# Post-norm decoder layer on one core: a six-bank ring, evictions and norm scalings on ScalarE, norm chains in pieces, and self-attention's value products as three fp16 products

## The edit

- The ring has six banks instead of four; the scores have one slot of two banks instead of two such slots.
- The eviction of k, the middle eviction of the cross-attention's transposed probabilities, the squares of the RMS norm and all three layer norm scalings go from VectorE to ScalarE. A new last step of the norm chain works out -mean x rstd for it.
- The chains of the norms (statistics, sums, Newton steps) are cut into pieces that are spread over the step list, and ORDER is changed.
- v and the transposed probabilities are evicted to an fp32 tile (scaled by 16 and 64), copied from there to an fp16 high half by ScalarE, and GpSimd writes the fp16 low half. Each value product is three fp16 matmuls.
- Loads and stores of expert weights are issued from ScalarE's queue instead of SyncE's.

```diff
+PROB_S, VALUE_S = 64.0, 16.0
...
-ORDER = "g x0 x1 s0 z1 p0 s1 p1 t0 s2 p2 t1 m0 s3 r0 p3 a0 t2 r1 p4 t3 o0 m1 r2 p5 r3 a1 y0 o1".split()
+ORDER = "g x0 x1 s0 z1 p0 p1 s1 t0 p2 r0 s2 t1 m0 p3 r1 s3 a0 p4 t2 o0 r2 t3 m1 y0 r3 a1 p5 o1".split()
...
-LAYER = (". . . . . . . n1s . n1r . n1n . . . . tx0 . tx1 . . cq0 . cq1 . . cs00 . cs01 . cs02 . cs03 . cs10 . cs11 . ce0 cs12 . cs13 . "
...
+LAYER = (". . . . . . . n1s0 . n1s1 . n1a . n1r0 . n1r1 . n1r2 . n1n . . . tx0 . tx1 . . cq0 . cq1 . . cs00 . cs01 . cs02 . cs03 . cs10 . cs11 . ce0 cs12 . cs13 . "
...
-                    steps = steps[:9] + [("sr", T + 1)] + steps[9:]
+                    steps = steps[:6] + [("sr", T + 1, 0)] + steps[6:11] + [("sr", T + 1, 1)] + steps[11:16] + [("sr", T + 1, 2)] + steps[16:]
...
-def norm_scale(dve, buffers, src, dst, signal):
...
+def norm_scale(act, buffers, src, dst, signal):
...
-        dve.tensor_scalar(dst[:, t, :], src[:, t, :], ag[:, t, 0:1], rstd[:, t:t + 1], ALU.subtract,
-                          ALU.mult).then_inc(signal, 1)
+        act.activation(dst[:, t, :], src[:, t, :], ACT.Identity, bias=shift[:, t:t + 1], scale=rstd[:, t:t + 1]).then_inc(signal, 1)
...
+    if part == 2:
+        chain.then(dve.scalar_tensor_tensor(out=shift[:, :], in0=ag[:, :, 0], scalar=-1.0, in1=rstd[:, :], op0=ALU.mult, op1=ALU.mult))
...
-        self.ps = ctx.enter_context(nc.psum_tensor("ps_work", [P, SLOTS, 512], F32))
-        self.rw = Ring(sem, "work", SLOTS)
...
+    def use_banks(self, nc, ctx, sem, name, slots):
+        self.slots = slots
+        self.ps = ctx.enter_context(nc.psum_tensor(f"ps_{name}", [P, slots, 512], F32))
+        self.rw = Ring(sem, name, slots)
...
-    if kind == "n1n":
-        norm_scale(dve, c.ln, y1, y1, c.s_x1)
...
-    if kind == "ca" and step[3] == 1:
-        t = step[2]
-        dve.wait_ge(*rw.full(use))
-        dve.tensor_copy(c.pT[:, t % 2, 4:8, :], at.rearrange("p (n t) -> p n t", n=4)).then_inc(drained, 1)
...
+    if kind == "n1n":
+        y1 = c.xy[:, T % 3, :, :]
+        act.wait_ge(c.s_chain, (2 * T + 1) * LN_STEPS)
+        norm_scale(act, c.ln, y1, y1, c.s_x1)
+    if kind == "n2n":
+        act.wait_ge(c.s_chain, (2 * T + 2) * LN_STEPS)
+        norm_scale(act, c.ln, c.xy[:, T % 3, :, :], c.x2, c.s_x2)
...
-    if kind == "ca" and step[3] != 1:
+    if kind == "ca":
...
-        v = sb("v_and_one", [P, 2, H, DH + 1])
+        v = sb("v_and_one_split", [P, 2, 2, H, DH + 1], F16)
+        v32 = sb("v_to_split", [P, 8, DH])
...
-        pT = sb("probs_transposed", [P, H, SEG])
+        pT = sb("probs_transposed_split", [P, 2, H, SEG], F16)
+        p32 = sb("probs_to_split", [P, 2, 4, SEG])
...
+        c.use_banks(nc, ctx, sem, "work", 6)
+        rw = c.rw
+        ps_s = ctx.enter_context(nc.psum_tensor("ps_s", [P, 2, 512], F32))
+
+        rs = Ring(sem, "score", 1)
...
+            pool.memset(v[:, :, 0, :, DH:DH + 1], VALUE_S).then_inc(s_static, 1)
+            pool.memset(v[:, :, 1, :, DH:DH + 1], 0.0).then_inc(s_static, 1)
...
+                elif kind == "p":
+                    n, k = step[1:]
+                    pool.wait_ge(s_v32, n * 2 + k - 3)
+                    half = slice(8 * (k - 4), 8 * (k - 4) + 8)
+                    pool.tensor_tensor(v[:, n % 2, 1, half, 0:DH], v32[:, :, :], v[:, n % 2, 0, half, 0:DH], ALU.subtract
+                                       ).then_inc(s_vlo, 1)
+                elif kind == "t":
+                    s, k = step[1:]
+                    four = slice(4 * k, 4 * k + 4)
+                    pool.wait_ge(s_p32, s * 4 + k + 1)
+                    pool.tensor_tensor(pT[:, 1, four, :], p32[:, k % 2, :, :], pT[:, 0, four, :], ALU.subtract).then_inc(s_plo, 1)
...
-                        pe.matmul(ps_s[:, k % 2, z, 0:2 * NK], identb[:, :], cmask[:, :, :], start=True, stop=False)
+                        pe.matmul(ps_s[:, z, 0:2 * NK], identb[:, :], cmask[:, :, :], start=True, stop=False)
...
-                            ins = pe.matmul(out[h][:, j * (DH + 1):(j + 1) * (DH + 1)], pT[:, head, :], v[:, s % 2, head, :],
-                                            start=False, stop=(j == 3))
-                        ins.then_inc(rw.filled[(use + h) % SLOTS], 1)
+                            for z, (zp, zv) in enumerate(PASSES):
+                                ins = pe.matmul(out[h][:, j * (DH + 1):(j + 1) * (DH + 1)], pT[:, zp, head, :], v[:, s % 2, zv, head, :],
+                                                start=False, stop=(j == 3 and z == 2))
+                        ins.then_inc(rw.filled[(use + h) % c.slots], 1)
...
-                if kind == "ss":
-                    T, b = step[1:]
-                    n = T * NB + b
-                    if b == 0:
-                        dve.wait_ge(x_in[T % 3], (T // 3 + 1) * 16)
-                    if n > 0:
-                        dve.wait_ge(s_sq, n)
-                    dve.tensor_tensor_reduce(square[:, :], c.xy[:, T % 3, b, :], c.xy[:, T % 3, b, :], 1.0 / D, 0.0,
-                                             ALU.mult, ALU.add, ms[:, n:n + 1]).then_inc(s_sq, 1)
...
+                    rms.then(dve.tensor_scalar(rstd_v[:, own], rstd[:, own], VALUE_S, None, ALU.mult))
...
-                if kind == "r" and step[2] % 2 == 1:
-                    n, k = step[1:]
-                    dve.wait_ge(*rw.full(use))
-                    dve.tensor_copy(kt[:, n % 2, 2 * (k - 1):2 * (k - 1) + 4, 0:SEG], at.rearrange("p (j t) -> p j t", j=4)
-                                    ).then_inc(drained, 1)
...
+                if kind == "ss":
+                    T, b = step[1:]
+                    n = T * NB + b
+                    if b == 0:
+                        act.wait_ge(x_in[T % 3], (T // 3 + 1) * 16)
+                    if n > 0:
+                        act.wait_ge(s_sq, n)
+                    act.activation(square[:, :], c.xy[:, T % 3, b, :], ACT.Square, scale=float(D) ** -0.5,
+                                   accum_out=ms[:, n:n + 1]).then_inc(s_sq, 1)
...
-                    act.activation(v[:, n % 2, 8 * (k - 4):8 * (k - 4) + 8, 0:DH], at.rearrange("p (h d) -> p h d", h=8), ACT.Copy,
-                                   scale=rstd[:, n:n + 1]).then_inc(drained, 1)
+                    if n * 2 + k > 4:
+                        act.wait_ge(s_vlo, n * 2 + k - 4)
+                    act.activation(v32[:, :, :], at.rearrange("p (h d) -> p h d", h=8), ACT.Copy,
+                                   scale=rstd_v[:, n:n + 1]).then_inc(drained, 1)
+                    act.wait_ge(*rw.done(use))
+                    act.activation(v[:, n % 2, 0, 8 * (k - 4):8 * (k - 4) + 8, 0:DH], v32[:, :, :], ACT.Copy).then_inc(s_v32, 1)
+                if kind == "r" and step[2] % 2 == 1:
+                    n, k = step[1:]
+                    act.wait_ge(*rw.full(use))
+                    act.copy(kt[:, n % 2, 2 * (k - 1):2 * (k - 1) + 4, 0:SEG], at.rearrange("p (j t) -> p j t", j=4)).then_inc(drained, 1)
...
-                    act.copy(pmT[:, k, :], at[:, 0:P]).then_inc(drained, 1)
+                    act.activation(pmT[:, k, :], at[:, 0:P], ACT.Copy, scale=PROB_S).then_inc(drained, 1)
                 if kind == "t":
                     s, k = step[1:]
                     act.wait_ge(*rw.full(use))
-                    act.copy(pT[:, 4 * k:4 * k + 4, :], at.rearrange("p (h t) -> p h t", h=4)).then_inc(drained, 1)
+                    if 4 * s + k >= 2:
+                        act.wait_ge(s_plo, 4 * s + k - 1)
+                    act.activation(p32[:, k % 2, :, :], at.rearrange("p (h t) -> p h t", h=4), ACT.Copy, scale=PROB_S).then_inc(drained, 1)
+                    act.wait_ge(*rw.done(use))
+                    act.activation(pT[:, 0, 4 * k:4 * k + 4, :], p32[:, k % 2, :, :], ACT.Copy).then_inc(s_p32, 1)
...
-                if kind == "fn":
-                    g, h = step[1:]
-                    if g * GT + h > 0:
-                        dve.wait_ge(s_out, 16 * (g * GT + h))
-                    norm_scale(dve, ln_final, acc[:, NB * h:NB * h + NB, :], fin, s_fin)
...
+                if kind == "fn":
+                    g, h = step[1:]
+                    T = g * GT + h
+                    act.wait_ge(s_final, FINAL[g, h])
+                    if T > 0:
+                        act.wait_ge(s_out, 16 * T)
+                    norm_scale(act, ln_final, acc[:, NB * h:NB * h + NB, :], fin, s_fin)
```

More of the change, by code:

```diff
@@ L102, in cross_steps @@
             yield None
-        elif step[0] == "n" or step[0] == "r" or step in ("ck", "cv", "cr", "re"):
+        elif step[0] == "n":
+            yield (step[:3], T) + tuple(int(k) for k in step[3:])
+        elif step[0] == "r" or step in ("ck", "cv", "cr", "re"):
             yield (step, T)
@@ L127, in attention_steps @@
     for step in segment_steps(-1):
-        work += [("sr", 0), step] if step[0] == "gain" else [step]
+        work += [("sr", 0, 0), ("sr", 0, 1), ("sr", 0, 2), step] if step[0] == "gain" else [step]
     for T in range(TILES):
@@ L263 @@
```

(59 more changed lines are left out.)

129 lines of the change are left out of this document (58 added, 71 removed).

## The computation

```python
# self-attention, 16 heads of 64, causal within segments of 128 tokens
x = seq * rsqrt(mean(seq * seq) + RMS_EPS) * g
q, k, v = split(x @ w_qkv.T); q, k = rope(q), rope(k)
k = concatenate([pmk, k]); v = concatenate([pmv, v])     # 16 memory tokens per head
attn = softmax(where(mask, q @ k.T * scale, -1e30))
out = (attn @ v) @ w_out.T
# cross-attention, 16 heads of 16, over 77 context tokens, with biases
# mixture of experts: softmax router, top 2 of 8, silu(x@w_gate) * (x@w_up) @ w_down, and a shared expert
x = layernorm(x + self_attention(x))
x = layernorm(x + cross_attention(x, ctx))
x = layernorm(x + experts(x))
```

## Baseline

| | before |
|---|---|
| time, median of 3 (range) | 1734.45 us (1732.0 to 1735.6) |
| profiled execution: time, span | 1737.07 us, 1735.2 us |
| busy TensorE / weight loads | 1524.7 / 1100.0 us |
| busy VectorE / ScalarE / GpSimd | 1032.2 / 681.6 / 467.1 us |
| granted TensorE clock, mean | 0.953 of full speed |
| rotary sum on GpSimd, 128x512 fp32, 128 times | 1286 ns each |
| exponentials of one head on ScalarE, 128x144, 512 times | 382 ns each |
| row minimum of four heads' scores on VectorE, 128 times | 752 ns each |

### Its profile

How to read it: one execution, slowest core, us unless ns; L and a number is a source line. 1 busy time by engine, 2 the same in 40 slices (tenths; PEclk the granted TensorE clock), 3 DMA queues, 4 the chain that set the end, 5 groups by cost and what they waited for, 6 DMA issues and landing times. The chain is left out here.

```text
span 1735.2 us, 29697 instructions
## 1 busy us (share of the span) xinstructions
PE 1524.7 (88%) x10360; PEld 1100.0 (63%) x10360; DVE 1032.2 (59%) x2751; ACT 681.6 (39%) x1597; POOL 467.1 (27%) x440
## 2 busy tenths in 40 slices
PE   4999989899989989988998899999659889999975
PEld 1666666567656656756665576677436767766743
DVE  5666656666666566567656565665236454466566
ACT  3444434344443444333434444343214344444411
POOL 1222322232332223222312322231145024041060
PEclk9999999999999999998999999999789999999988
DMA  6071001000100110010001001000391145254241
GB/s 193 1 253 37 19 19 59 19 19 19 62 19 19 42 54 19 19 61 19 19 19 60 19 19 63 19 10 12 120 333 55 61 150 162 87 163 141 89 131 49
DMA packets 99740, 118.57 MB, mean 68 GB/s; under 512 B 15895, under 2 KB 88132, under 8 KB 99601
## 3 DMA queue, kind: packets, MB, share of 16 engines
q1 hardware_dynamic: 91824, 96.75, 17.5%
q0 software_dynamic: 6144, 16.79, 3.1%
q10 hardware_dynamic: 1632, 3.15, 0.5%
HBM read 64.62 MB, written 52.04 MB: 67 GB/s over the span
## 5 line engine op out<-in xcount | busy, mean ns | idle before, releaser
L1097 PE MATMUL ps_work<-w_qkv_split,x_transposed_split 128*128 128x512 f16 x1152 | 293.7, 393 | 20.5 <-DVE x_transposed_split L1220 8.7
L1040 POOL TENSOR_TENSOR roped<-rot_cos,rot_sin 128x512 f32<-128x512 f32 x128 | 164.6, 1286 | 528.1 <-DVE rot_sin L1241 527.5
L1331 ACT ACTIVATE probs<-ps_s,score_bias 128x144 f32<-128x144 f32 x512 | 152.9, 382 | 315.8 <-DVE score_bias L1250 315.4
L1097 PEld LDWEIGHTS ps_work<-w_qkv_split,x_transposed_split 128*128 128x128 f16 x1152 | 110.9, 101 | 140.5 <-issue 37.6
L1145 PEld LDWEIGHTS ps_work<-v_and_one,probs_transposed 128*128 128x128 f32 x1024 | 121.2, 194 | 22.0 <-issue 22.0
L1238 DVE TENSOR_TENSOR rot_cos<-ps_work,rope_scaled 128x512 f32<-128x512 f32 x128 | 88.1, 688 | 74.7 <-PE ps_work L1097 70.7
L1145 PE MATMUL ps_work<-v_and_one,probs_transposed 128*128 128x65 f32 x1024 | 130.1, 281 | 0.0
L521 POOL TENSOR_TENSOR x_scores<-x_scores,x_max 128x1232 f32<-128x1232 f32 x32 | 72.3, 2260 | 213.7 <-DVE x_max L698 213.7
L1604 DVE SCALAR_TENSOR_TENSOR silu_gate<-ps_m,silu_gate 128x352 f32<-128x352 f32 (+2 forms) x102 | 57.3, 561 | 121.8 <-PE ps_m L1568 67.1
L1504 POOL DMA_INDIRECT x_scores<-values_by_expert,pair_place x64 | 62.9, 983 | 177.2 <-DMA values_by_expert<-pairs_out 125.8
L1250 DVE TENSOR_REDUCE score_bias<-ps_s 128x4 f32<-128x576 f32 x128 | 96.2, 752 | 20.0 <-PE ps_s L1119 18.1
(11 more groups left out here) (195 smaller groups left out, 2990.3 us busy)
## 6 DMA issues: line engine op xcount, KB each, us to landing
expert_split<-expert_weights_split SPq DMA_DIRECT2D x27, 384.0 KB, 2.7
tokens_by_expert<-zero_rows SPq DMA_DIRECT2D x2, 4992.0 KB, 25.4
x_then_y<-tokens_by_expert SPq DMA_DIRECT2D x78, 128.0 KB
values_by_expert<-pairs_out SPq DMA_DIRECT2D x78, 128.0 KB, 1.8
x_then_y<-in_x SPq DMA_DIRECT2D x8, 512.0 KB, 4.5
x_rows<-x_heads_then_x SPq DMA_DIRECT2D x8, 512.0 KB, 2.9
x_split_rows<-x_transposed_split SPq DMA_DIRECT2D x8, 512.0 KB, 3.0
x_split_loaded<-x_split_rows SPq DMA_DIRECT2D x8, 512.0 KB, 6.9
```

Source lines behind the costliest of these rows:

```text
L1040: pool.tensor_tensor(roped[:, k, :, :].rearrange("p h (s j) -> p s h j", s=2), rot_a[:, k % 2, :].rearrange("p (s h j) -> p s h j", s=2, h=8),
L1097: ins = pe.matmul(at, xT[:, zx, h, :], wqkv[:, zw, h, ch * 512:(ch + 1) * 512], start=(h == 0 and z == 0), stop=(h == KD - 1 and z == 2))
L1331: ins = act.activation(prob[:, 4 * k + h, :], ps_s[:, k % 2, h % 2, (h // 2) * NK:(h // 2 + 1) * NK], ACT.Exp, bias=nm[:, 4 * k + h:4 * k ...
```

## Forecast, written ahead of the run

TensorE was taken to set the pace in the attention stage, with the expert stage barely changed: 1734 - 30 (value products) - 50 (idle time) + 20 (new waits) = 1674 us, 1625 to 1730 in 8 of 10 cases.

## Measured

Change in run time: +0.89%.

The changed kernel takes 1749.39 us (median of 7 runs, 1743.21 to 1757.12) against 1733.79 us (median of 7, 1731.56 to 1736.12) before: a ratio of 1.0089, 95% interval 1.0063 to 1.0115. It is slower by about 15 us. The profiled execution has a span of 1747.6 us.

A forecast was written before the change was run, and what follows sets the result against it.

The forecast's parts named there:

- Three make 171 ns, 58 ns less than now, and 512 of them save 30 us.: Attention value products: three fp16 matmuls, each bound by a 57 ns weight load, replace one 229 ns fp32 product, saving 30 us.
- The alternative that the prediction named: Attention value products: if the weight load does not bind, a quarter of 109 ns per matmul saves up to 75 us.
- I give back half, 50 us: Attention stage: banks, k's copy, squares and norm scalings off VectorE, and split norm chains remove half of TensorE's 100 us idle.
- I charge 20 us of new waits: Attention stage: halves passing through ScalarE twice and GpSimd once, plus the single score slot, add 20 us.
- The strongest way to the other side: Attention stage: one score slot and GpSimd's queue behind ScalarE's cost over 3 us per segment, ending at 1755 us; slower 0.13.
- The chance given to a slower kernel: Whole kernel: probability 0.13 that the change makes it slower, against 0.84 faster and 0.03 within 0.2%.

## Looking back

### Why the prediction was wrong

**The main cause.** The three fp16 products need halves that are not there in time. For each four heads' probabilities ScalarE passes over the data twice (0.60 and 0.63 us) and GpSimd once (1.17 us), one behind the other, in queues that work in order. With that path cut for the probabilities alone (ScalarE writes the high half in one pass, the low half is a tile of zeros) and the same matmuls, the changed kernel took 1663.6 us instead of 1749.4. With the products back in fp32 and all else of the change kept, it took 1691.1 us, against 1733.8 before. So the rest of the change gained 43 us, the fp16 products then cost 58 us, and the sum is the measured 15 us. In the attention stage, which ends at the experts' first matmul, TensorE idled for 141 us in the kernel before, for 208 in the changed kernel and for 157 with the path cut.

**"Three make 171 ns, 58 ns less than now, and 512 of them save 30 us."** The direction was right and the size too small. The matmuls start 31 ns apart, a product takes 94 ns instead of 229, and TensorE's work falls by 69 us by the timeline, or by 71 us between the kernel with fp32 products and the one with the path cut, both at a granted clock of 0.96. This term was mis-sized: the assumption that a weight load of 57 ns, half of the fp32 record's 114 ns, sets the pace was wrong. The alternative that the prediction named, up to 75 us, is close to what was measured.

**"I give back half, 50 us" of the idle time, for the banks, the order, the evictions and norms.** This was about right as a total: without the fp16 products this part of the change measured 43 us less, with whatever the single score slot costs already taken off. Only part of it is idle time: between the profiled executions, 36 us apart, 17 us lie in TensorE's idle time of the attention stage (141.1 to 123.7), 11 us in its busy time there, and 7 us in the expert stage, which varies by several us between kernels. That the moves of evictions do much of it is not borne out: with the fp16 products in place, putting them back on VectorE changed the time by 3 us, from 1749.4 to 1752.6. What VectorE then lost may hide what ScalarE won, so this settles only their sum.

**"I charge 20 us of new waits"** for the halves' passes and the single score slot. This is the step that failed. For the halves alone the charge should have been about 127 us: the 69 us that the products save and the 58 us by which the kernel got slower all the same. Two things were not seen. First, the added steps are serial for each product: leaving out GpSimd's step for the probabilities alone gave 1696.3 us, leaving out ScalarE's second pass over them alone 1703.2 us, some 50 us for each, though GpSimd was only 39% and ScalarE 51% busy. A sum of busy times can't show this; one way through the trace of the changed kernel does. Transposes of probabilities start at 644.12 us, ScalarE's first pass over them at 646.35, its second ends at 647.62, GpSimd's step ends at 648.88, and TensorE, which waited 1.49 us, starts the product step at 649.13. That the length of this way, and not the load of the two queues, makes all of the cost is argued, not shown.

Second, the granted clock fell with the waits. The same 8046 matmul records were busy for 1065.6 us in the changed kernel and for 1027.7 us with the path cut, and of this time 141 and 75 us lay at half speed, so some 33 of these 38 us look like TensorE work and are clock. Total idle time does not give this alone: with GpSimd's step left out TensorE idled for 180 us and was busy for 1035.8, with ScalarE's pass left out for 177 and 1050.1.

One wait grew and is not the cause. Before the output projection TensorE waited 5.5 us in the kernel before, 13.8 with fp32 products and 30.4 in the changed kernel, because ScalarE's queue came late to the heads' outputs. With the path cut it still waited 28.6 us there, in a kernel 86 us faster. What makes this wait (v's two passes, which stayed, or products that are done sooner) was not separated.

The Trainium skill, "TensorE: Matmul & The Clock Gate", section "What's actually happening", has this clock pass between 1.2 and 2.4 GHz with TensorE's recent activity. The trace agrees. After a gap of 3.40 us at 1229.8, the twelve matmuls of the output projection took 2.72 us, where they take 1.47 us at full clock, and the granted clock of 1233 to 1239 us was 0.72, a part of it at the lower level:

```profile
1229.00:1233.00 4.00, 0.81 (x9) 0.55 (x8) 0.63 (x2) 3.24 (x7) 1.12 (x1) 1.00 0.05 17
1233.00:1239.00 6.00, 4.48 (x26) 2.92 (x26) 1.91 (x4) 2.25 (x8) 0.00 (x0) 0.72 0.22 76
```

**The strongest way to the other side** that the prediction named was one score slot together with GpSimd's queue behind ScalarE's, over 3 us more for each of 32 segments, ending at 1755 us. The half on the queues was the cause, and the time came close to it. The half on the score slot was not what turned the gain into a loss: TensorE waited 17.5 us for it in the changed kernel and 17.3 us in the one that took 1691.1 us. What the slot costs in both is open. The chance given to a slower kernel, 0.13, was too low for a mechanism whose steps could be read off the diff.

**What stays open.** The fp16 products alone cost the kernel before 21 us, but 58 us on top of the rest of the change. Putting the moved evictions back gained nothing. The new order may be the reason. It leaves three steps of self-attention instead of five between the last transposes of a segment's probabilities and the second product step, and still four before the first. TensorE's waits at the first of the two, over the whole stage, are 18.8 us in the changed kernel and 20.2 us with the fp16 products in the kernel before, with its old order; at the second they are 18.2 and 3.7 us. It also leaves three steps instead of five between the transposes of the heads' outputs and the projection that uses them. A kernel with the halves, six banks and the old order was not run. Nor was the second score slot under the new order, which needs more than four banks to run to its end.

### What to carry to other kernels

Cheaper matmuls can be worth less than nothing if their operands arrive later: before splitting an operand into halves, add up the serial steps from the instruction that makes it to the one that uses it, with the queues they stand in, and compare that with the distance in TensorE's order. Here each of the two further passes, of 0.63 and 1.17 us, cost about 50 us over 128 uses, on engines about half idle. And judge a bundled change part by part: here one part gained 43 us and the other lost 58. Nor is a wait that grew a cause yet: the one before the output projection went from 5.5 to 30.4 us, and the kernel with the path cut won 86 us with 28.6 us of it left.

### What the runs showed of the hardware that was not expected

- fp16 matmuls of 128x128 weights and 65 columns started 31 ns apart (24 in 0.75 us), each with its own weight load; fp32 ones took 229 ns for each product. The Trainium skill, "TensorE: Matmul & The Clock Gate", section "Weight-path perf modes — Fast Weight Load (FWL) and DoubleRow", says that loads of 128 weights that aren't fp32 run in a faster way by themselves. The 31 ns agree: a record of the fp32 matmul with its weight load took 114 ns.
- A small VectorE instruction can last as long as GpSimd's instruction beside it. In the changed kernel:

```profile
645.77 1.27 POOL L1042 TENSOR_TENSOR roped<-rot_cos,rot_sin 128x512 f32<-128x512 f32 x1
...
645.87 1.19 DVE L321 TENSOR_SCALAR ln_tmp_b<-ln_tmp_a 128x4 int32<-128x4 int32 x1
```

The same instruction took 0.17 us elsewhere; here it ends at 647.06, GpSimd's at 647.04. The Trainium skill, "SBUF — State Buffer", section "SBUF: two separate sides", tells of an exclusive lock on a port pair of these two engines, and the two ends agree with it. It does not explain what the probabilities' path cost: the layer norm chain's work in its temporary tile took VectorE 38.9 us in the changed kernel and 39.1 us with GpSimd's steps for the probabilities gone, and all of VectorE's work in the attention stage 697.1 and 695.5 us.
